# Half the tokens normalised inside the last attention group, a causal mask moved from TensorE to VectorE, and group loads cut in halves

### What is the reference?

```python
# block 0: 16 heads of 16, keys = 1024 tokens and 77 of a context
scores = einsum('bthd,bshd->bhts', q, k) / sqrt(16)
scores = where((j >= t) | (j <= i), scores, -inf)      # causal over the tokens
x = x + softmax(scores) @ v                            # then a feed-forward part

# block 1: three layers, 4 heads of 64; layer 0 looks at the context, 1 and 2 at enc itself
out = softmax(relu(q Wq) relu(k Wk)^T / 8 + key_mask) * query_mask @ relu(v Wv) + q
enc = gamma * (out - mean(out)) / (std(out, ddof=1) + 1e-8) + beta
enc = leaky_relu(enc @ Wff + bff, 0.2) + enc
```

### Which lines change?

The last group of each later 4-head attention also normalises chunks 0 and 1; the layer stage between them skips its first four steps and normalises chunks 2 and 3 earlier in its order; the last normalisation is interleaved with its feed-forward part. In all layer stages group 0's loads go out by halves of the columns, and VectorE takes the first six maxima ahead of the last step's other work. In block 0's attention the causal mask for the maxima is added by VectorE instead of by a TensorE product, the loop over groups is unrolled, and the first group is no longer made in two halves.

```diff
-        A.loop = self_keys and not masked
+        A.loop = False
-        A.halved = self_keys
+        A.halved = self_keys and dh == 64
+        A.norm = norm
...
-                                 keys[0:rows, h, k0:k0 + wide], start=True, stop=not diag, skip_group_check=True)
+                                 keys[0:rows, h, k0:k0 + wide], start=True, stop=True, skip_group_check=True)
                     at += wide
-                    if diag:
-                        m = e.matmul(PS[:, bank, at - P:at], IDB[:, :], CM_S[:, :], start=False, stop=True,
-                                     skip_group_check=True)
...
-                m = e.tensor_reduce(maxp[:, h, qt, half:half + 1], PS[:, bank, at:at + wide], AX.X, ALU.max)
+                if qt // 4 == half:
+                    m = e.tensor_tensor_reduce(CAUSAL_SCR[i % 2][:, at:at + wide], PS[:, bank, at:at + wide],
+                                               CAUSAL[:, CH - wide:CH], 1.0, LOWEST, ALU.add, ALU.max,
+                                               maxp[:, h, qt, half:half + 1])
+                else:
+                    m = e.tensor_reduce(maxp[:, h, qt, half:half + 1], PS[:, bank, at:at + wide], AX.X, ALU.max)
...
+    def norm_scalar(e, nm, idx):
+        if idx == 9:
+            for c in range(NC // B):
+                square_root(e, nm, c)
+        for t in {10: (0, 1), 11: (2,), 12: (3, 4), 13: (5,), 14: (6,), 15: (7,)}.get(idx, ()):
+            e.wait_ge(nm.scale_ready, t // 4 + 1)
+            z = e.activation(Y3[:, t, :], X[:, t, :], ACT.Identity, scale=RS[:, t:t + 1], bias=NB[:, t:t + 1])
+            if t % 4 == 3:
+                z.then_inc(nm.normed, 1)
+
+    def norm_vector(e, nm, idx):
+        statistics, scales, _ = ln_steps(e, nm, X, "unbiased", 1e-8, add=Y3)
+        if idx in (3, 5):
+            e.drain()
+            statistics(idx // 2 - 1)
+        if idx == 9:
+            for c in range(NC // B):
+                scales(c)
...
+    def last_norm_vector(e, nm, sq):
+        ...
+        for c in range(NC):
+            if c + 2 < NC:
+                statistics(c + 2)
+            add_bias(c)
+            if c + 2 < NC:
+                scales(c + 2)
+            e.drain()
+            square_vector(e, sq, row(RB, ROWS_L1, "bff2"), (2 * c, 2 * c + 1))
...
-        norm = -1 if front else 0
+        norm = -1 if front else 1
...
-        for t in range(LSTEPS):
+        for t in range(0 if front else 4, LSTEPS):
...
+            if t == FIRST_PASS:
+                e.memset(MXP[:, :], LOWEST)
+                e.wait_ge(s.taken, turns["mask", 1, 0] + 1)
+                e.drain()
+                first_maxima(first_pass(A, t)[:6])
...
+                if i == 8:
+                    ...
+                    load_group(e, A, 0, 0, (3,))
...
-                if c == 2:
-                    ...
-                    load_first(e, A, j)
+                if c in (1, 2) and j > 0:
+                    ...
+                    load_group(e, A, 0, 0, (j - 1,), slice((c - 1) * CH, c * CH))
```

More of the change, by code:

```diff
@@ L214, in program @@
     ONEB = sb("ones_bf", [P, P], BF16)
-    CM_S = sb("causal_q_rows", [P, P], BF16)
+    CAUSAL = MB[:, 0:CH]
+    CM_S = CAUSAL[:, CH - P:CH]
+    CAUSAL_SCR = [SCR[:, :], MB[:, CH:3 * CH].bitcast(F32)]
     CM_T = sb("causal_k_rows", [P, P], BF16)
@@ L336, in load_pool @@
         fill(e, IDB[:, :], 0.0)
-        fill(e, CM_S[:, :], 0.0)
+        fill(e, CAUSAL, 0.0)
         fill(e, CM_T[:, :], 0.0)
@@ L716, in attention @@
     def attention(stage, dh, groups, ctx_keys=False, self_keys=False, causal=False, window=False, scale=1.0,
-                  masked=False, query_mask=False, constants_kept=False):
+                  masked=False, query_mask=False, constants_kept=False, norm=None):
         A = Attention(dh=dh, n=groups, ctx=ctx_keys, self_keys=self_keys, causal=causal, window=window, scale=scale,
@@ L763, in attention @@
             A.loads = 4
-        A.first_loads = (4 if dh == 16 else 7) * (not self_keys)
+        A.first_loads = (4 if dh == 16 else 7) * (not self_keys) + 4 * (dh == 64 and self_keys)
         A.constants_kept = constants_kept
@@ L880, in slot_v, with low_loaded, load_group @@
         return V_SLOTS[u] if A.self else VS1[:, g * P:(g + 1) * P]
-    def load_group(e, A, g, u, pieces=(0, 1, 2, 3)):
+    def low_loaded(A, g):
+        return (g // A.slots + 1) * 48 + 32 * (slot_of(A, g) == 0)
+    def load_group(e, A, g, u, pieces=(0, 1, 2, 3), cols=slice(0, T)):
         sem = A.s.loaded[u]
@@ L906, in rows @@
             def rows(parts, part):
-                return parts[part, g * P:(g + 1) * P, :].rearrange("(h d) n -> d h n", h=2)
-            loads = [(0, qa[0:64], rows(Q2, 0)), (1, qa[64:P], rows(Q2, 1))]
+                return parts[part, g * P:(g + 1) * P, cols].rearrange("(h d) n -> d h n", h=2)
+            loads = [(0, qa[0:64, :, cols], rows(Q2, 0)), (1, qa[64:P, :, cols], rows(Q2, 1))]
             if A.self:
-                loads += [(0, ka[0:64], rows(K2, 0)), (1, ka[64:P], rows(K2, 0))]
-            loads += [(2, qb[0:64], rows(Q2, 0))]
+                loads += [(0, ka[0:64, :, cols], rows(K2, 0)), (1, ka[64:P, :, cols], rows(K2, 0))]
+            loads += [(2, qb[0:64, :, cols], rows(Q2, 0))]
             if A.self:
-                loads += [(2, kb[0:64], rows(K2, 1)),
+                loads += [(2, kb[0:64, :, cols], rows(K2, 1)),
                           (3, VS[:, u, 0:1024], V64.rearrange("b g p t w -> (b g) p (t w)")[g])]
@@ L950, in send_maximum_rows @@
         if A.self and A.dh == 64:
-            e.wait_ge(s.loaded[u + 2], (g // A.slots + 1) * 48)
+            e.wait_ge(s.loaded[u + 2], low_loaded(A, g))
         e.wait_ge(s.max_split, g + 1 + A.halved)
@@ L964, in send_first_rows @@
         if A.dh == 64:
-            e.wait_ge(s.loaded[2], 48)
+            e.wait_ge(s.loaded[2], low_loaded(A, 0))
         e.wait_ge(s.max_split, c + 1)
@@ L1074, in attention_chunk @@
                     wide = min(CH, (qt + 1) * P - half * CH) if A.causal else CH
-                    diag = A.causal and qt // 4 == half
                     k0 = half * CH + (P if A.dh == 16 else 0)
                     m = e.matmul(PS[:, bank, at:at + wide], q[0:rows, h, qt * P:(qt + 1) * P],
-                                 keys[0:rows, h, k0:k0 + wide], start=True, stop=not diag, skip_group_check=True)
+                                 keys[0:rows, h, k0:k0 + wide], start=True, stop=True, skip_group_check=True)
                     at += wide
-                    if diag:
-                        m = e.matmul(PS[:, bank, at - P:at], IDB[:, :], CM_S[:, :], start=False, stop=True,
-                                     skip_group_check=True)
         elif w == "M":
@@ L1164, in run @@
             if A.self and A.dh == 64:
-                e.wait_ge(s.loaded[slot_of(A, r) + 2], (r // A.slots + 1) * 48)
+                e.wait_ge(s.loaded[slot_of(A, r) + 2], low_loaded(A, r))
             if A.halved and r == 0:
@@ L1217, in run @@
                                      bias=bias).then_inc(s.p_ready, 1)
+                if A.norm is not None and r == A.n - 1:
+                    norm_scalar(e, A.norm, t.index)
         each_step(A, e, run)
@@ L1351, in run @@
                         output(w, n, bank, g + dg, k)
+                if A.norm is not None and r == A.n - 1:
+                    norm_vector(e, A.norm, idx)
         each_step(A, e, run)
@@ L1786, in square_tensor, with square_vector @@
             m.then_inc(s.product2, 1)
-    def square_vector(e, s, leaky):
-        for j in range(NT // 2):
+    def last_norm_vector(e, nm, sq):
+        statistics, scales, add_bias = ln_steps(e, nm, X, "unbiased", 1e-8, add=Y3,
+                                                weighted=(X, row(RB, ROWS_L1, "beta2")))
+        for c in range(NC):
[6 more added lines that the diff above has]
+            square_vector(e, sq, row(RB, ROWS_L1, "bff2"), (2 * c, 2 * c + 1))
+    def square_vector(e, s, leaky, pairs_of_tiles):
+        for j in pairs_of_tiles:
             e.wait_ge(s.product2, j + 1)
@@ L2116, in layer_scalar @@
                 take("y", c - 1, (COLS["gamma"] + 2 * l, COLS["beta"] + 2 * l))
+            if i == 2 and not front and ok(norm):
+                square_root(e, nm, c + norm)
             if front and t < NT:
@@ L2122, in layer_scalar @@
                 take_weights(t - 1)
-            if i == 1 and ok(norm):
+            if i == 1 and front and ok(norm):
                 square_root(e, nm, c + norm)
@@ L2126, in layer_scalar @@
                 take("x", c + 1)
-            if i == 1 and ok(norm):
+            if i == (1 if front else 3) and ok(norm):
                 normalise(e, nm, c + norm, X, Y3, "unbiased")
@@ L2212, in layer_vector, with first_maxima @@
             query_sums(0)
-        for t in range(LSTEPS):
+        def first_maxima(items):
+            for w, dg, k, n, bank in items:
+                e.wait_ge(A.s.chunk_ready, n + 1)
+                if w in "AL":
```

(49 more changed lines are left out.)

### What did one profiled run look like?

The page is one execution under the profiler, slowest core; times in us unless marked ns, Lnnn a source line. Parts: engine busy times, 40 slices in busy tenths (PEclk is TensorE's granted clock), DMA queues, the critical chain, the costliest instruction groups (busy, mean ns, idle before and its releaser), DMA issues. The chain is left out here.

```text
span 1710.4 us, 23183 instructions
## 1 busy us (share of the span) xinstructions
PE 1394.2 (82%) x7755; PEld 813.7 (48%) x7755; DVE 1032.1 (60%) x2390; ACT 755.2 (44%) x1058; POOL 518.1 (30%) x330
## 2 busy tenths in 40 slices
PE   5857999899849978788999839799996678487897
PEld 3523344344338856543344326344442567244796
DVE  6657777677264346756566147575553766676754
ACT  5312555455766544532333434233333633344564
POOL 4000000000041033215777921068776346100312
PEclk9859999999979988988999968799998789799998
DMA  6960333330000000274312203633300000650001
GB/s 234 256 133 2 53 53 53 54 53 2 14 13 1 1 1 21 89 223 88 84 42 61 92 1 136 197 87 87 87 25 25 1 1 1 146 102 12 1 1 49
DMA packets 78175, 110.40 MB, mean 65 GB/s; under 512 B 16431, under 2 KB 55529, under 8 KB 76265
## 3 DMA queue, kind: packets, MB, share of 16 engines
q1 hardware_dynamic: 78057, 108.91, 25.6%
HBM read 70.55 MB, written 37.80 MB: 63 GB/s over the span
## 5 line engine op out<-in xcount | busy, mean ns | idle before, releaser
L1216 ACT ACTIVATE x_feat<-banks,key_bias 128x1024 f32<-128x1024 f32 x160 | 176.5, 1115 | 272.5 <-PE banks L1122 196.4
L1044 POOL TENSOR_TENSOR x_feat<-x_feat 128x1024 f32<-128x1024 f32 x112 | 265.8, 2373 | 67.3 <-ACT x_feat L1216 54.7
L1077 PE MATMUL banks<-stacks 128*128 128x512 f32 (+4 forms) x640 | 235.7, 408 | 34.7 <-DVE max_parts L1240 13.4
L1216 ACT ACTIVATE x_feat<-banks 128x1024 f32<-128x1024 f32 (+3 forms) x224 | 180.7, 839 | 164.4 <-PE banks L1116 107.9
L1137 PE MATMUL banks<-x_feat,v_group 128*64 128x512 f32 (+4 forms) x1312 | 229.5, 564 | 11.5 <-ACT x_feat L1216 10.8
L1246 DVE TENSOR_REDUCE max_parts<-banks 128x1 f32<-128x512 f32 (+3 forms) x384 | 191.6, 552 | 40.8 <-PE banks L1077 24.3
L1077 PEld LDWEIGHTS banks<-stacks 96*128 96x128 bf16 (+1 forms) x640 | 85.5, 141 | 201.2 <-DVE max_parts L1240 93.4
L1376 POOL TENSOR_TENSOR stacks<-w_even,stacks 128x512 fp32r<-128x512 f32 x16 | 21.9, 1400 | 495.6 <-ACT stacks L1368 495.6
L1113 PE MATMUL banks<-stacks 99*128 99x512 bf16 (+3 forms) x512 | 141.7, 350 | 22.2 <-DMA stacks<-neg_max_parts 13.5
L1240 DVE CUSTOM_DVE_ANT_0 scratch<-banks,mask_rows 128x512 f32<-128x512 f32 x128 | 88.3, 690 | 55.5 <-PE banks L1077 55.2
L1121 PE MATMUL banks<-stacks 128*128 128x512 f32 x256 | 110.3, 431 | 9.4 <-DMA stacks<-neg_max_parts_r 9.4
(11 more groups left out here) (267 smaller groups left out, 2483.5 us busy)
## 6 DMA issues: line engine op xcount, KB each, us to landing
stacks<-q_parts_r SPq DMA_DIRECT2D x24, 512.0 KB, 8.2
stacks<-k_parts_r SPq DMA_DIRECT2D x24, 512.0 KB, 10.8
q_parts_r<-stacks SPq DMA_DIRECT2D x16, 512.0 KB, 2.8
k_parts_r<-stacks SPq DMA_DIRECT2D x16, 512.0 KB, 4.3
v_group<-v SPq DMA_DIRECT2D x14, 512.0 KB, 14.8
q_parts<-y_tok SPq DMA_DIRECT2D x16, 384.0 KB, 6.0
stacks<-q_parts SPq DMA_DIRECT2D x16, 384.0 KB, 5.2
w_even<-in_w SPq DMA_DIRECT2D x4, 1024.0 KB, 6.7
```

Source lines behind the costliest of these rows:

```text
L1044: e.tensor_tensor(total, total, p, ALU.add)
L1077: m = e.matmul(PS[:, bank, at:at + wide], q[0:rows, h, qt * P:(qt + 1) * P], keys[0:rows, h, k0:k0 + wide], start=True, stop=not diag, ski ...
L1216: e.activation(dst, PS[:, 2 * (st % 2):2 * (st % 2) + 2, 0:CH - t.q0], ACT.Exp, scale=A.scale, bias=bias).then_inc(s.p_ready, 1)
```

### How fast was the old version?

| what | value |
|---|---|
| profiled execution | 1712.14 us, span 1710.4 us |
| median of three | 1718.94 us |
| busy share PE / DVE / ACT / POOL | 82% / 60% / 44% / 30% |
| 200 to 250 us (block 0's attention) | PE 47.08, DVE 38.07, ACT 26.99 us of 50, clock 1.00 |
| 990 to 1000 us (layer stage) | PE 1.94, DVE 3.43, ACT 3.56 us of 10, clock 0.50 |
| 1320 to 1330 us (last normalisation) | PE 1.94, DVE 9.25, ACT 5.03 us of 10, clock 0.50 |
| L1246 DVE reduce of 512 | 686 ns each |
| L1240 DVE add and reduce of 512 | 688 to 690 ns each |

### Did it help?

Run time went down by 3.1%.

The changed kernel takes 1661.26 us in the median (1658.23 to 1667.0, four runs), the kernel before 1719.18: a ratio of 0.9692, 95% interval 0.9665 to 0.9718, or 58 us less. The two profiled executions are 1712.14 and 1664.12 us.

The account below looks back on a forecast made before the run. Chains, more than any engine's total, were taken to bound the kernel where the change acts. Terms 17 + 12 + 10 - 4 + 7.5 + 5 = 47.5 us turned 1719 into 1671 us, range 1651 to 1694.

Parts of the forecast that it names:

- Feed-forward product 17 us earlier behind the first later attention: Behind the first later attention: with chunks 0 and 1 ready, the product starts near 989.5 instead of 1007.08, 17 us less.
- 12 us less behind the last attention: Behind the last attention: VectorE nearly full, so only two chunks' statistics and scales (about 8 us) and few waits leave.
- 5 us in each of two layer stages from half loads and early maxima: End of each layer stage: ScalarE's 4.26 us store wait and TensorE's 6.78 us maxima wait shrink, 10 us together.
- The norm's work in each last group costs 2 us, 4 together: Last group of each later attention: square roots, table loads and eight activations enter where GpSimd sets the pace, 4 us more.
- The mask gives TensorE 15 us of which VectorE's dearer instruction lets half arrive, 7.5: Block 0's attention: 32 mask products a group leave TensorE at 60 ns each; VectorE pays about 0.08 us per masked part.
- The unhalved first group, 5 us: Block 0's first group: starts some 17 us later but runs like the others, 5 us less.
- the way to 1735 us: Block 0: VectorE becomes the limit, masked parts and unhalved start cost more, half the layers' gain lost; slower had chance 0.03.

### Why was the prediction right in its time, and where its terms were off?

The forecast was 1671 us, with 1651 to 1694 around it and 0.93 for faster; 1661.26 was measured, 58 us less than the kernel before, and 48.0 us less in the two profiled executions. The main cause is that block 0's attention starts better and goes from one group to the next faster: with its mask, its loop and its halved first group all put back the kernel takes 1693.1 us, 32 more (28 in the profiled executions). By the traces before and after the change its last group's maximum rows go out 26.5 us earlier. The second cause is the normalisation of half the tokens, which ran alone, with TensorE waiting 8.9 and 9.5 us inside it. Put back behind the attentions it makes the kernel 21 us slower (1682.0 against 1661.3), of which 15 lie in the stages that it touches; the rest is in code that both kernels share. The loads in halves and the early maxima are the third, 7 us in their stages. Term by term:

- *Feed-forward product 17 us earlier behind the first later attention:* right. 19.5 us lay between the attention's last output and that product, now 2.9. The whole layer stage got 25.4 us shorter (121.6 to 96.2), of which 5.1 belong to loads and maxima; some 4 more stood in no term.
- *12 us less behind the last attention, as VectorE is nearly full there and only about 8 us of its work and a few waits go:* mis-sized; it was 8.6 (45.9 to 37.4). VectorE did lose 9 us of work there, but its busy time fell only from 38.4 to 34.7 us and its idle time from 7.6 to 2.6: of the instructions that stay, those with two inputs in SBUF got 5 us longer in sum, where they now run beside GpSimd's (two of the eight L1842 took 2.1 us in place of 0.69).
- *5 us in each of two layer stages from half loads and early maxima:* 5.1 in the second and 1.8 in the first (spans; the medians say 11 for both together, with 9 us of doubt). The row that the term rests on, a wait of 4.26 us for a store behind a load, stood at the end of the second stage alone. In the trace of the kernel before the end of the first has no such wait, and TensorE waits 2.4 us there for the maxima and not 6.8; I doubled the term unread.
- *The norm's work in each last group costs 2 us, 4 together:* mis-sized; it cost 7.2 and 6.7. I counted work and not order. VectorE's queue has the scales ahead of the copy of the denominators, TensorE waits 4.4 us for that copy and runs at half clock for 5.4 us behind it, and its scores, ScalarE's exponential (6.0 us idle) and GpSimd's add (4.8) wait behind it. With the same work and the scales two steps later the last groups got 5.4 and 4.6 us shorter.
- *The mask gives TensorE 15 us of which VectorE's dearer instruction lets half arrive, 7.5:* the size was about right (9.1 us in the spans with the mask alone put back, 15 in the medians), its reasoning was not. VectorE is busy 31.0 us a group with the mask and 31.2 without. The 60 ns that I took for each of TensorE's products, 1.9 us a group, were too many: 1.3 us arrive, 41 ns each.
- *The unhalved first group, 5 us:* right in sign, half in size: 10.6 us in the spans, 13.5 in the medians. The halves sent 24 small DMAs, each dozen taking 7.5 us, where a whole group sends three in 1.9, and TensorE waited 11.6 us for such rows where it now waits 5.3.
- *The loop:* not in the sum at all, though the diff removes it. It cost 0.6 us in each group and 5.5 where it goes round, 8.5 us between the two spans (3.3 in the medians). The trace of the kernel before had it, as one step of 46.6 us among steps of 41.6; I took the mean of six, 42.7, and so left it out.

In the profiled executions the sum was too low by some 19 us (loop 8.5, first group 5.6, the rest of the layer stage 3.7, mask 1.6) and too high by some 17 (last groups 9.9, last stage 3.4, first layer stage 3.2, the early product 0.4). That they nearly cancel is luck, and it is why the time came out inside the range. In the medians the forecast saving of 47.5 us is 10 short of the 58. VectorE did not become the limit in block 0, where it is busy 31.0 us of the 39.6 of a group, so the way to 1735 us didn't open. That figure doesn't follow from its terms either: 256 parts at 0.2 us are 51 us more, the start 25 more and the half of the layers' 35 us that is left 17.5 less, which gives 1778.

A note on VectorE's two long scales: L413, two inputs of 128x4, takes 2.21 and 2.12 us beside GpSimd's adds and 0.16 us in the kernel before, where GpSimd was idle, while L406, one input, stays at 0.16 to 0.30. The Trainium skill, "SBUF — State Buffer", section "SBUF: two separate sides", says that a VectorE instruction with two SBUF inputs and a GpSimd instruction that reads SBUF share a pair of ports as an exclusive lock, held for the whole instruction, by the one that starts first. The trace agrees: the two GpSimd adds began 0.16 and 0.25 us ahead of the two L413, lasted 2.36 and 2.35 us, and each L413 ended within 0.02 us of its add. One of the longer L1842 of the last stage starts 0.84 us behind such an instruction of GpSimd and ends 0.55 us behind it, where it takes 0.69 us alone:

```profile
1283.56 2.36 POOL L437 TENSOR_TENSOR x_res<-y_tok,rows_odd 128x1024 f32<-128x1024 f32 x1 [3.83 <-ACT y_tok L447]
...
1284.40 2.07 DVE L1842 SCALAR_TENSOR_TENSOR o_feat<-scratch 128x512 f32<-128x512 f32 x1
```

### What carries over to other kernels?

Work that goes into another stage's gaps is priced by what stands behind it in each engine's queue, not by its length: put it behind the copies that TensorE waits for. Before a mean distance enters a sum, read the single distances; one step of 46.6 among 41.6 was a loop going round. A wait read at one place of a stage is only multiplied by the times the stage runs once it has been seen in each of them. And what a step is worth is read in the stages that it touches: here 6 of the 21 us that putting the norms back cost lay in code that was the same in both kernels.

### What did the runs show of the hardware?

- The add of a mask row and the maximum in one VectorE instruction cost no more than the maximum alone, at 512 columns (0.68 us beside 0.69) and in the sum of a group, in spite of 32 accumulator reads of 0.08 us.
- A tiny two-input instruction of VectorE took 0.16 us where GpSimd was idle and up to 2.2 us beside its adds; the other way round, GpSimd's add took 3.1 to 3.4 us in place of 2.4 beside VectorE's residual add and statistics.
- A loop's turn held TensorE for 3.1 to 3.5 us, and the clock granted in that group was 0.93 in place of 1.00.
- The same code of the last block took 131.5 and 135.0 us in two executions, at mean clocks of 0.95 and 0.96 against 0.88 and 0.94. The first stretch of a later attention, the same code, took 55.6 to 56.0 us in twelve cases and 59.3 to 59.5 in four, the latter at a mean clock of 0.89 to 0.90 where the others had 0.92 to 0.94.
